# The last step of a one-core language tower gets an order of its own

## The diff under test

The last step no longer uses the general step. On TensorE it runs scores(31), attention(31), ffn(30), ffn(31). Each row of attention(31) waits for its own two turned halves, by a semaphore for each row; each row of ffn(31) does the same. The turned halves of the last normalised rows go into `q_hi` and `q_lo`, which are free after the last scores, instead of `n2t_hi` and `n2t_lo`, which still hold those of batch 30. On VectorE the ffn additions of batch 30 stand behind the whole second layernorm of batch 31; on GpSimd its bias additions stand behind the low halves of the probabilities, and those of batch 31 are spread between the low halves of the normalised rows; on SyncE the four stores of batch 30 stand among and behind the last transposes. ScalarE's order stays.

```diff
--- before.py
+++ after.py
@@ -212,6 +212,9 @@
         n2_scale_ready = sem("n2_scale_ready")
         n2_ready, n2_high, n2_split = sem("n2_ready"), sem("n2_high"), sem("n2_split")
         n2t_landed = sem("n2t_landed")
+
+        last_pt_landed = [sem(f"last_pt_landed{j}") for j in range(NT)]
+        last_n2t_landed = [sem(f"last_n2t_landed{j}") for j in range(NT)]
         h1_ffn_ready = sem("h1_ffn_ready")
         f_ready = sem("f_ready")
         y_ready = sem("y_ready")
@@ -378,7 +381,29 @@
             step(B - 4, 0)
             step(B - 3, 1, FR=False)
             step(B - 2, 0, TW=False, FR=False)
-            step(B - 1, 1, TW=False, FR=False)
+            sp.wait_ge(o_ready, 4 * B - 4)
+            for j in range(NT):
+                sp.wait_ge(p_high, 4 * B - 4 + (j + 1))
+                sp.dma_start_transpose(pt_hi[:, :, half(j)], p_hi[:, j, :]).then_inc(last_pt_landed[j], 16)
+                sp.wait_ge(p_split, 4 * B - 4 + (j + 1))
+                sp.dma_start_transpose(pt_lo[:, :, half(j)], p_lo[:, j, :]).then_inc(last_pt_landed[j], 16)
+
+            def turn_last_n2(j):
+                sp.wait_ge(n2_high, 4 * B - 4 + (j + 1))
+
+                sp.wait_ge(scores_ready, 4 * B)
+                sp.dma_start_transpose(q_hi[:, :, half(j)], n2_hi[:, j, :]).then_inc(last_n2t_landed[j], 16)
+                sp.wait_ge(n2_split, 4 * B - 4 + (j + 1))
+                sp.dma_start_transpose(q_lo[:, :, half(j)], n2_lo[:, j, :]).then_inc(last_n2t_landed[j], 16)
+
+            turn_last_n2(0)
+            turn_last_n2(1)
+            store(B - 2, 0, 0)
+            turn_last_n2(2)
+            store(B - 2, 0, 1)
+            turn_last_n2(3)
+            store(B - 2, 0, 2)
+            store(B - 2, 0, 3)
             for j in range(NT):
                 store(B - 1, 1, j)
             sp.wait_ge(y_stored, 64 * B)
@@ -448,13 +473,12 @@
                     nc.gpsimd.tensor_tensor(out=res[p][:, j, :], in0=h[p][:, j, :], in1=attn_bias[:, :],
                                             op=ALU.add).then_inc(res_ready, 1)
 
-            def add_ffn_bias(b, p):
-                if early(b, 1):
+            def add_ffn_bias(b, p, j):
+                if early(b, 1) and j == 0:
                     pool.wait_ge(ffn_loaded, 32)
-                for j in range(NT):
-                    pool.wait_ge(n2_ready, 4 * b + (j + 1))
-                    nc.gpsimd.tensor_tensor(out=res[p][:, j, :], in0=res[p][:, j, :], in1=b_ffn_sb[:, :],
-                                            op=ALU.add).then_inc(h1_ffn_ready, 1)
+                pool.wait_ge(n2_ready, 4 * b + (j + 1))
+                nc.gpsimd.tensor_tensor(out=res[p][:, j, :], in0=res[p][:, j, :], in1=b_ffn_sb[:, :],
+                                        op=ALU.add).then_inc(h1_ffn_ready, 1)
 
             gather(0)
             gather(1)
@@ -468,7 +492,8 @@
             def step(b, p, S=True, G=True, QV=True, TW=True, FR=True, more=True):
                 f, g, e = b + 1, b + 2, b + 3
                 if G:
-                    add_ffn_bias(b - 1, 1 - p)
+                    for j in range(NT):
+                        add_ffn_bias(b - 1, 1 - p, j)
                 if S:
                     p_rest(b, 0)
                     p_rest(b, 1)
@@ -505,8 +530,18 @@
             step(B - 4, 0, more=False)
             step(B - 3, 1, FR=False, more=False)
             step(B - 2, 0, TW=False, FR=False, more=False)
-            step(B - 1, 1, QV=False, TW=False, FR=False, more=False)
-            add_ffn_bias(B - 1, 1)
+            for j in range(NT):
+                p_rest(B - 1, j)
+            for j in range(NT):
+                add_ffn_bias(B - 2, 0, j)
+            n2_rest(B - 1, 0)
+            n2_rest(B - 1, 1)
+            add_ffn_bias(B - 1, 1, 0)
+            n2_rest(B - 1, 2)
+            add_ffn_bias(B - 1, 1, 1)
+            n2_rest(B - 1, 3)
+            add_ffn_bias(B - 1, 1, 2)
+            add_ffn_bias(B - 1, 1, 3)
 
         @block.tensor
         def _(pe):
@@ -568,19 +603,20 @@
                 split_product(mm[SCORE_BANK[j]], lambda c: q_hi[:, c, half(j)], lambda c: q_lo[:, c, half(j)],
                               lambda c: nt_hi[p][:, c, :], lambda c: nt_lo[p][:, c, :], scores_ready)
 
-            def attend(b, j):
-                if j == 0:
+            def attend(b, j, landed=False):
+                if j == 0 and not landed:
                     pe.wait_ge(pt_landed, 128 * b + 128)
                 split_product(mm[ATTEND_BANK[j]], lambda c: pt_hi[:, c, half(j)], lambda c: pt_lo[:, c, half(j)],
                               lambda c: v_hi[:, c, :], lambda c: v_lo[:, c, :], o_ready)
 
-            def ffn(b, j):
-                if j == 0:
+            def ffn(b, j, turned=None):
+                if j == 0 and turned is None:
                     pe.wait_ge(n2t_landed, 128 * b + 128)
                 dst = mm[FFN_BANK[j]]
+                t_hi, t_lo = turned or (n2t_hi, n2t_lo)
                 for c in range(NT):
-                    nc.tensor.matmul(dst[:, :], n2t_hi[:, c, half(j)], tern[:, c, :], start=(c == 0), stop=False)
-                    last = nc.tensor.matmul(dst[:, :], n2t_lo[:, c, half(j)], tern[:, c, :],
+                    nc.tensor.matmul(dst[:, :], t_hi[:, c, half(j)], tern[:, c, :], start=(c == 0), stop=False)
+                    last = nc.tensor.matmul(dst[:, :], t_lo[:, c, half(j)], tern[:, c, :],
                                             start=False, stop=(c == NT - 1))
                 last.then_inc(f_ready, 1)
 
@@ -718,13 +754,23 @@
             step(B - 4, 0)
             step(B - 3, 1)
             step(B - 2, 0, TW=False)
-            step(B - 1, 1, QV=False, TW=False)
-            pe.wait_ge(h1_ready, 4 * B - 1)
-            ffn(B - 1, 0)
-            pe.wait_ge(h1_ready, 4 * B)
-            ffn(B - 1, 1)
-            ffn(B - 1, 2)
-            ffn(B - 1, 3)
+            for j in range(NT):
+                scores(B - 1, 1, j)
+
+            pe.wait_ge(v_split, 4 * B)
+            for j in range(NT):
+                pe.wait_ge(last_pt_landed[j], 32)
+
+                pe.wait_ge(prob_ready, 4 * B - 4 + (3, 4, 4, 4)[j])
+                attend(B - 1, j, landed=True)
+            for j in range(NT):
+
+                pe.wait_ge(h1_ready, 4 * B - 4 + (3, 4, 4, 4)[j])
+                ffn(B - 2, j)
+            for j in range(NT):
+                pe.wait_ge(last_n2t_landed[j], 32)
+                pe.wait_ge(y_ready, 4 * B - 8 + (j + 1))
+                ffn(B - 1, j, turned=(q_hi, q_lo))
 
         @block.scalar
         def _(act):
@@ -1241,7 +1287,17 @@
             step(B - 4, 0)
             step(B - 3, 1, FR=False)
             step(B - 2, 0, TW=False, FR=False)
-            step(B - 1, 1, QV=False, TW=False, FR=False)
+            for j in range(NT):
+                score_shift(B - 1, j)
+            add_attention(B - 1, 1, 0)
+            ln2_stats(B - 1, 1, 0)
+            for j in range(1, NT):
+                add_attention(B - 1, 1, j)
+                ln2_scale(B - 1, j - 1)
+                ln2_stats(B - 1, 1, j)
+            ln2_scale(B - 1, 3)
+            for j in range(NT):
+                add_ffn(B - 2, 0, j)
             for j in range(NT):
                 add_ffn(B - 1, 1, j)
 
```

## The program it belongs to

```python
def reference(x, ...):
    h = tok(x, ...)                                        # (32, 512, 512)
    h = h + attn(layernorm(h), w_qkv, b_qkv, w_out, b_out)
    h = h + ffn(layernorm(h), weight, bias)
    return h

def attn(n, ...):
    q, k, v = split(einsum('bsh,oh->bso', n, w_qkv) + b_qkv)
    probs = softmax(einsum('bqh,bkh->bqk', q, k) / sqrt(512))
    return einsum('bsh,oh->bso', einsum('bqk,bkh->bqh', probs, v), w_out) + b_out

def ffn(n, weight, bias):
    scale = mean(abs(weight))
    tern = clip(round(weight / (scale + 1e-10)), -1, 1)    # ternary weights
    return einsum('bsi,oi->bso', n, tern * scale) + bias
```

## Baseline

| what | value |
| --- | --- |
| time, median of 3 runs | 1768.45 us (1764.58 to 1768.49) |
| the profiled execution: its own time, its span | 1770.05 us, 1768.3 us |
| busy share of TensorE, VectorE, ScalarE, GpSimd | 98%, 70%, 52%, 55% |
| chain that ended last: share of TensorE, VectorE, ScalarE, DMA | 80%, 7%, 4%, 2% |
| TensorE busy in 1740 to 1745, 1745 to 1750, 1750 to 1755 us | 4.49, 0.00, 0.00 us |
| granted TensorE clock there, and in 1755 to 1760 us | 1.00, 0.68, 0.50, 0.50 |
| VectorE's longest wait in the last 100 us, for the ffn of batch 31 | 9.1 us |

### Its profile

One profiled execution on the slowest core, in us unless ns is written; L12 is line 12 of the kernel. 1 busy time (PEld: TensorE's weight loads), 2 busy tenths in 40 slices (PEclk: granted clock), 3 DMA queues, 4 the chain that ended last, 5 costly groups with the idle time before them and its releaser, 6 DMA issues.

```text
span 1768.3 us, 28691 instructions
## 1 busy us (share of the span) xinstructions
PE 1724.7 (98%) x7898; PEld 787.9 (45%) x7898; DVE 1237.2 (70%) x2940; ACT 913.2 (52%) x1771; POOL 981.3 (55%) x874
## 2 busy tenths in 40 slices
PE   7889999999999999999999999999999999999996
PEld 3334444444444444444444444444444444444442
DVE  4767667777776777767777777777777677776553
ACT  2345555455555545555554565555455454545532
POOL 3345556556565655656565555655555556555532
PEclk8889999999999999999999999999999999999998
DMA  6233544454344444444444444444534444544423
GB/s 193 66 71 78 114 105 112 105 119 100 84 117 105 111 106 113 93 99 116 104 110 113 93 102 107 112 104 110 121 78 109 107 110 104 117 102 90 90 65 91
DMA packets 537061, 183.17 MB, mean 104 GB/s; under 512 B 494656, under 2 KB 511552, under 8 KB 537024
## 3 DMA queue, kind: packets, MB, share of 16 engines
q1 hardware_dynamic: 532928, 174.34, 42.7%
q0 software_dynamic: 4096, 8.40, 2.1%
HBM read 23.21 MB, written 41.94 MB: 37 GB/s over the span
## 4 chain that ended last, share of the span: by engine, by line
PE 80%; DVE 7%; ACT 4%; issue 4%; DMA 2%; SPq 2%; POOL 0%; DVEq 0%; ACTq 0%; POOLq 0%
PE mm L515 21%; PE mm L516 21%; PE mm L517 21%; PE mm L582 5%; PE mm L583 5%; ACT w_sb L796 1%; DMA sel_t_lo<-sel_n_lo 1%; PE fr L525 1%; PE fr L526 1%; PE fr L527 1%; PE mm L598 1%; PE fr L539 1%; DVE stats L994 1%; DVE s_max L1044 1%; PE fr L540 1%
## 5 line engine op out<-in xcount | busy, mean ns | idle before, releaser
L438 POOL TENSOR_TENSOR n_lo<-w_sb,n_hi 128x512 f16<-128x512 f32 x128 | 148.4, 1159 | 247.1 <-ACT n_hi L803 246.8
L431 POOL TENSOR_TENSOR w_sb<-w_sb 128x512 f16<-128x512 f32 x128 | 152.0, 1187 | 192.1 <-ACT w_sb L825 192.0
L807 ACT ACTIVATE q_hi<-mm,q_bias 128x512 f16<-128x512 f32 x128 | 87.9, 687 | 248.6 <-PE mm L517 248.6
L582 PE MATMUL mm<-tern,n2t_hi 128*128 128x512 f16 x512 | 195.5, 382 | 10.9 <-DMA n2t_lo<-n_lo 10.9
L515 PE MATMUL mm<-nt_hi,m_hi 128*128 128x512 f16 x512 | 195.9, 383 | 6.5 <-DMA nt_lo<-n_lo 3.8
L515 PE MATMUL mm<-vo_hi,nt_hi 128*128 128x512 f16 x512 | 195.3, 381 | 6.5 <-DVE q_lo L1030 6.5
L516 PE MATMUL mm<-nt_lo,m_hi 128*128 128x512 f16 x512 | 195.9, 383 | 0.0
L517 PE MATMUL mm<-nt_hi,m_lo 128*128 128x512 f16 x512 | 195.8, 382 | 0.0
L583 PE MATMUL mm<-tern,n2t_lo 128*128 128x512 f16 x512 | 195.5, 382 | 0.0
L516 PE MATMUL mm<-vo_lo,nt_hi 128*128 128x512 f16 x512 | 195.2, 381 | 0.0
L517 PE MATMUL mm<-vo_hi,nt_lo 128*128 128x512 f16 x512 | 195.1, 381 | 0.0
(11 more groups left out here) (129 smaller groups left out, 3382.9 us busy)
## 6 DMA issues: line engine op xcount, KB each, us to landing
out_h<-res SPq DMA_DIRECT2D x64, 256.0 KB, 2.7
out_h<-w_sb SPq DMA_DIRECT2D x64, 256.0 KB, 2.6
x_turn<-x_blk SPq DMA_DIRECT2D x32, 256.0 KB, 2.2
x_t<-x_turn SPq DMA_DIRECT2D x128, 64.0 KB, 2.8
w_sb<-in_w_qkv SPq DMA_DIRECT2D x8, 256.0 KB, 4.6
gathered_sb<-in_emb,idx POOLq DMA_INDIRECT x128
nt_hi<-n_hi SPq DMA_TRANSPOSE x128, 2.3
nt_lo<-n_lo SPq DMA_TRANSPOSE x128, 2.3
```

The costliest lines, as they stand in the source:

```text
L431: nc.gpsimd.tensor_tensor(out=p_lo[:, j, :], in0=prob[:, j, :], in1=p_hi[:, j, :], op=ALU.subtract).then_inc(p_split, 1)
L438: nc.gpsimd.tensor_tensor(out=n2_lo[:, j, :], in0=n2[:, j, :], in1=n2_hi[:, j, :], op=ALU.subtract).then_inc(n2_split, 1)
L582: nc.tensor.matmul(dst[:, :], n2t_hi[:, c, half(j)], tern[:, c, :], start=(c == 0), stop=False)
L807: nc.scalar.activation(q_hi[:, j, :], mm[QUERY_BANK[j]][:, :], ACT.Identity, bias=q_bias[:, j:j + 1]).then_inc(q_high, 1)
```

## Measured

The kernel now needs 0.58% less time.

The changed kernel takes 1757.22 us (median; 1756.42 to 1757.81). Runs of the kernel before beside it have a median of 1768.32 us. The ratio is 0.9942 with a 95% interval of 0.9925 to 0.9959, so 7 to 13 us are gained. The profiled execution took 1757.81 us, its span is 1756.0 us.

A forecast was written before the change was run, and what follows sets the result against it. TensorE bounds the kernel up to the last attention, then a chain through VectorE, ScalarE, GpSimd and transposing DMAs. Last ffn row ends at 1752.1, plus 3.3 us: 1755.4 in place of 1768.3; predicted 1755.5 us, range 1751 to 1760.

The forecast's parts named there:

- Attention starts 7.9 us earlier: Last step on TensorE: attention(31) straight behind the scores starts at 1726.1, 7.9 us earlier, taking the whole layernorm chain along.
- Rows find their operands just in time: Attention(31): low probability halves of rows 0 and 3, issued at 1722.46 and 1731.20, land about 2.5 us later, in time.
- SyncE's detour: Last transposes: SyncE waits with batch 30's first store until 1742.9, turning row 2 late; gain 12.9 us, without it 15.
- The landing of the last row: End of the last transposes: row 3, turned behind another store, is there at 1750.3; the last ffn row ends at 1752.1.
- The last ffn: TensorE's end: ffn(30) takes 6.9 us inside the former gap, ffn(31) rows 0 and 1 follow at full clock, to 1746.9.
- The other side: Last step: transposes wait for stores, attention rows stall; some 4 us per turned row, all four 16 us, 1771; slower 0.02.

## Looking back

### Why the prediction was right, and which of its steps missed

The forecast was 1755.5 us, a gain of 12.9; measured were 1757.22 us by the median, 11.1 below the kernel before, and a gain of 11.6 us in the part of the program that the change touches (49.9 us from the first score maximum of batch 31 to the end before, 38.3 after).

**The main cause.** The end of the program hangs on a chain from attention(31) over the layernorm to the transposes and the last ffn. The change shortens it at two places, and each was measured with the other undone. With the last ffn row by row but ffn(30) ahead of attention again, the end part took 42.1 us: 7.8 us come of leaving only one ffn row behind the last landing. With attention first but the last ffn waiting for all its rows, it took 45.9 us: 4.0 us come of the earlier attention. The sum is 11.8, the whole change 11.6, and the traces of kernels with attention first differ by some 0.4 us at the last layernorm coefficient.

**Attention starts 7.9 us earlier.** Right: the first attention addition moved from 18.45 to 10.46 us behind the score maximum, 8.0 us. It needs the wait for each row. With one wait for all turned probability rows, attention started at 14.6 us in place of 7.6 and the end part took 47.3 us, 5.2 more than with the old order and a row-wise last ffn.

**"Rows find their operands just in time".** This step missed. The low half of the third attention row took 4.4 us to land in place of the 2.5 assumed, and TensorE stood 0.8 us. Of the 8.0 us, 7.5 reached the last layernorm coefficient. The forecast had read the low halves of rows 0 and 3 alone. The trace of the kernel before has the warning: the high half of row 1, issued at 1723.77 us, took 4.1 us to land there and the low half behind it 3.3 us. It cost nothing, since attention started only behind ffn(30), at 1733.95.

**SyncE's detour.** The prediction had SyncE wait with the first store of batch 30 for VectorE, and so turn rows 2 and 3 late, at a price of 2.1 us. The mechanism is right, and was shown: of the 7.5 us only 4.7 reached the issue of the last low half, and with the four stores behind the last transposes the end part took 35.8 us, 2.5 us less than with the change as it is. That the size came out as forecast is in part luck. Of the 2.5 us, 0.4 is a shorter pause in the attention, ahead of all these stores, and of the 2.1 us that are left some 0.8 is the last low half landing in 2.5 in place of 3.3 us, which the forecast did not have.

**The landing of the last row.** This term was mis-sized. The forecast had the last low half landed 31.9 us behind the first score maximum. It landed 33.1 us behind it, 1.2 us later, and the end came 1.3 us later than forecast: some 0.4 us by a later issue and 0.8 us by a landing of 3.3 us in place of about 2.5. This is most of the difference between the 12.9 us forecast and the 11.6 found.

The store ahead of it is the obvious suspect. The Trainium skill's page DMA: Bandwidth & Descriptors, § Issuing engines are not separate DMA queues, says that all DMAs run on the same 16 engines and interleave. By that rule a store in flight could stretch a transpose; the trace does not bear it out as the cause here. The three halves issued behind the stores before the last one, at 1742.93, 1744.21 and 1746.19 us, landed in 2.4 to 2.5 us. And in the four kernels without a store among the last transposes (the kernel before, the same with its pause filled, the old order with a row-wise last ffn, and the stores put last), one high half of the normalised rows took 3.3 to 3.5 us.

What goes with the slow landings is another transfer. The profile lists two DMA queues of the kind "instruction", which moved three packets in the end part of the changed kernel. One moved at 1729.3 us, under the 4.4 us landing of the probabilities, one at 1749.3, under the 3.3 us landing of the last low half, and one at 1741.9, when no transpose was in flight. Their lines for the end part of the changed kernel (queue, kind, packets, MB, share of the DMA engines' time):

```profile
q14 instruction: 2, 0.02, 0.2%
q8 instruction: 1, 0.02, 0.1%
```

It is the same in all seven traces: each of the 20 halves that took 3.1 us or more was in flight while such a packet moved. No run moved a packet by itself, so that it is the cause is not shown.

**The last ffn.** Its four rows took 9.7 us after a pause of 10.9 us in which the granted clock had fallen to 0.50, the lower level of 1.2 GHz. Now three rows run ahead of the last landing, and the fourth, 8 matmuls at the clock of 1.00, ends 2.0 us behind it. The prediction's 6.9 us for ffn(30) and its full clock for ffn(31) held. Part of this is the clock alone: with the pause of the kernel before filled by 48 idle matmuls and nothing else changed, the last ffn took 7.2 us and the end part 47.4 us, 2.5 us less. The Trainium skill, TensorE: Matmul & The Clock Gate, § Part 1: The HAM clock gate, says that the throttled state is the default and activity releases it. The trace agrees: half clock after pauses of 10.9, 7.3 and 6.8 us, and 0.43 us from matmul to matmul in place of 0.22, with 0.22 again further on in the same work.

**The other side.** The forecast allowed for transposes that wait for the stores ahead of them, at 4 us a row, a price that no row of the kernel before shows. They did not wait: of the four halves behind a store three landed in 2.4 to 2.5 us and the last in 3.3.

### What to carry to other kernels

In the last iteration of a pipelined loop, move the work that starts the longest chain ahead of independent work, and let each row wait for its own operands: here the order was worth 4.0 us and the row-wise last stage 7.8, and with one common wait for attention's rows only 2.6 us of the 11.6 were left of both. Then look at the in-order queues beside the chain. A store that waited for an engine busy with the chain kept a ready transpose back: row 2's high half, ready at 1740.32 us, was issued at 1742.93, and the store's own issue was only 0.3 us of that. Put such stores behind the transposes. And read the landings of every row in the trace, not of the first and the last: the slow one was in the middle. When a change touches only the end of a long program, compare the traces from a common event near it; here the 1700 us in front varied by 7 us.

### What the runs showed of the hardware

- The granted clock stayed at 1.00 over pauses of 1.0 to 1.9 us between ffn rows, 3 us apart, and was at half after pauses of 6.8 us and more. But in the run in which attention waited for all rows, a pause of 2.0 us ahead of the last ffn row was followed by slow matmuls all the same: the granted clock was 0.61 in 1759.4 to 1762.6 us, and the row took 3.1 us in place of 2.0, where the same pause in the changed kernel cost nothing. A short pause is no guarantee.
- Four ffn rows after a long pause took 9.7 to 9.9 us from the first matmul to the last addition, not twice the 7.2 us of the run with the pause filled: in the kernel before only the first 12 of their 32 matmuls were slow.
- A transposed 128 x 512 half mostly lands 2.4 to 2.6 us after its issue starts. The slow ones come with a packet of an "instruction" queue, as this table shows for the last step of all seven kernels. Each entry has the time of the packet in us from the start of the span, then the half with the longest landing in flight, and its landing in us:

| kernel | under the probabilities | under the normalised rows | none in flight |
| --- | --- | --- | --- |
| before | 1725.8: row 1, high, 4.1 | 1747.4: row 1, high, 3.5 | |
| before, pause filled | 1721.8: row 1, high, 4.1 | 1743.5: row 1, high, 3.3 | |
| old order, last ffn by row | 1727.8: row 1, high, 4.1 | 1749.5: row 1, high, 3.3 | |
| changed | 1729.3: row 2, low, 4.4 | 1749.3: row 3, low, 3.3 | 1741.9 |
| changed, last ffn waits for all rows | 1724.8: row 2, low, 4.0 | 1744.8: row 3, low, 3.2 | 1737.4 |
| changed, stores put last | 1727.1: row 2, low, 4.0 | 1740.1: row 2, high, 3.3 | |
| changed, attention waits for all rows | | 1758.1: row 3, low, 3.1 | 1734.1, 1750.7 |

- The halves of the probabilities that were in flight together with the slowest took 3.1 to 3.7 us, and in the six traces that have such a landing SyncE also has one issue of 1.8 to 2.2 us among issues of 1.2 to 1.3. The seventh, in which the packet came after the last of them had landed, has neither.
